# Reciprocal roots, the first transform, a convolution and a pooled mean moved between engines, and the stretches of an image cut elsewhere

## The chip, the cores and the metric

One core of one Trainium2 chip runs the whole program. The metric is device time in microseconds (us) of one execution. The kernel before took 9012.83 us (median of 3 runs, 9000.92 to 9014.3).

## What is computed

Eight images of 192 channels and 48 x 48 points go through four layers, all in float32:

- **Layer 0**: an input projection to 2 x 384 channels, a 3 x 3 depthwise convolution with SiLU, a selective scan over the 2304 points with 16 states a channel (`h = a*h + b`, `y = sum h*c`), a layer norm over the 384 channels, a gate `silu(z)`, an output projection fused with a 1 x 1 convolution, an instance norm over the points, and `x + normed`.
- **Layer 1**: the mean of each channel over the points goes through two small matrices and gives each channel four taps of a masked 3 x 3 convolution.
- **Layer 2**: a layer norm, a 2-D Fourier transform, a small two-layer network with GELU on each frequency, the inverse transform, then a layer norm and a channel MLP with GELU.
- **Layer 3**: a layer norm, a 16 x 16 hypercomplex product over windows of 4 x 4 points, GELU, a projection, a layer norm and a channel MLP.

The products of layer 3 are taken after a Walsh-Hadamard transform over the 16 positions of a window (four steps of sums and differences), with corrections by the windows as they were.

## The kernel before, in words

`Core.together` (lines 223 to 248) makes one block of the program: each engine runs a list of instructions of its own, and a barrier (line 226) ends the block. A block is called a **stretch** here. In a stretch several stages run beside each other. Every stage is a generator for each engine that yields a due time between 0 and 1 before each group of instructions; `merged` (line 47) writes the groups of all stages in order of due time into the one list of that engine. So an engine meets the work in an order fixed at build time, and a wait in one stage holds up what stands behind it of every other.

A scan piece is 8 of the 48 rows (384 points), so six pieces are an image. `opening` (line 1783) has eight stretches: two that set weights up, five that scan pieces 1 to 5 of image 0, and one that scans piece 0 of image 1 and ends image 0's instance norm. `image` (line 1825) has six stretches, called here stretch 1 to 6 of an image. Each runs one slice of layers 1 to 3 of image b beside the scan of one piece of the next image. The eight images make 48 stretches. The last image has no scan beside it, and the one before it has one in five of its stretches. The slices are cut by `CUTS` (line 1742) from the list `UNITS` (line 1739), in which `freq` stands 13 times, once for each chunk of the frequency network: before, stretch 1 has chunks 1 to 3, stretch 2 chunks 4 to 11, stretch 3 chunks 12 and 13. `SHARES`, `LAG`, `BEND`, `SIDE`, `ADDED` and `INSTANCE` (lines 1745 to 1760) place the due times.

Beside a scan (`scan`, line 635: 24 steps, each two states of one third of the channels) run `finish` of the piece before (line 770) and `prepare` of the piece to come (line 476).

- Scan step: ScalarE makes two decays (line 661) in groups of `DG` = 2 steps; VectorE makes the inputs (line 700, after a wait for the PSUM sum of two steps earlier), two scans (line 725), the product with c (line 705) and in the steps that `n_added` picks adds both states (line 710); TensorE adds into PSUM by an identity (line 763, one matmul where VectorE added, else two).
- `prepare`: projection, then the depthwise convolution as nine VectorE instructions for each third (lines 610 and 613) or nine TensorE matmuls by diagonal matrices (line 543). In the opening and in stretch 4 one third goes to TensorE, elsewhere none.
- `finish`: mean, square, `Sqrt` on ScalarE (line 842), reciprocal on VectorE (line 822), gate, output projection. `layer_norm` does `Sqrt` and reciprocal at lines 1142 and 1124.
- `pooled_taps` (line 922, start of stretch 1): load x, add the normed image (line 945), sum over the points on ScalarE (line 962), two small matmuls, taps, eight diagonals (line 968); then the masked convolution (line 1029).
- Stretch 4 ends layer 2, and does `layer_norm` with TensorE transposes (line 1174) and ScalarE copies into windows (line 1150), the forward transform as 16 VectorE instructions (line 1542), the products, and the inverse transform as 16 more.

Of the kernel before, what the change touches and what calls it, by code (L numbers as in the profile page):

```python
# [18 lines left out]
ALU = mybir.AluOpType  # L19
# [3 lines left out]
H = W = 48  # L23
# [119 lines left out]
class Core:  # L143
# [19 lines left out]

    def in_sequence(self, shares, *stages):
# [85 lines left out]
    def even(self):  # L250

        if self.parity:
# [9 lines left out]
             f2=[128, NF, C], proj=[98, 2, C], flip=[96, 1], row_f=[98, 96], row_i=[96, 96], col_f=[96, 96], col_i=[96, 96], ident=[128, 128])  # L262
# [119 lines left out]
def setup_sedenion(k):  # L382

    nc, d = k.nc, k.d
    loaded, w_ready, b_mm, tmp_s, stored, below = k.sems(6)
# [68 lines left out]
    return dict(sync=sync, vector=vector, tensor=tensor)  # L454
# [5 lines left out]
class Piece:  # L460

    def __init__(self, j, x, u, delta, du, bc, acc):
        self.j, self.x, self.u, self.delta, self.du, self.bc, self.acc = j, x, u, delta, du, bc, acc
        self.bc_out = self.delta_done = self.out_mm = None
# [11 lines left out]
def prepare(k, piece, work, loaded, conv_on_pe=True, banks_free=None):  # L476
# [6 lines left out]
    n_dve = ND - 1 if conv_on_pe else ND  # L483
# [5 lines left out]
    CONV = ND  # L489
    XP = ND + ND - n_dve  # L490
    DT = XP + 1
    emptied = ([(copied, m + 1) for m in range(ND)] + [(u_done, 1)] * (ND - n_dve) + [(xp_done, 1)]
# [31 lines left out]
    def tensor(pe):  # L524
# [10 lines left out]
        for tap in range(9 if conv_on_pe else 0):  # L535
            yield .15 + .3 * tap / 9
            if tap == 0:
                pe.wait_ge(copied, ND)
                bank_free(pe, CONV)
                if j in (0, NT - 1):  # L540
                    pe.wait_ge(border, 3 if j == 0 else 1)
            dy, dx = divmod(tap, 3)
            last = nc.tensor.matmul(bank(CONV)[:, 0:TT].rearrange("p (r c) -> p r c", c=W), k.conv_diag[:, tap, :],
                                    k.xin[:, ND - 1, dy:dy + TR, dx:dx + W], start=tap == 0, stop=tap == 8)
            if tap == 8:
                last.then_inc(conv_pe, 1)
# [16 lines left out]
    def scalar(act):  # L563
# [9 lines left out]
        if conv_on_pe:  # L573
            yield .5
            act.wait_ge(conv_pe, 1)
            nc.scalar.activation(piece.u[:, ND - 1, :], bank(CONV)[:, 0:TT], ACT.Silu,
                                 bias=v[:, CONV_B, ND - 1:ND]).then_inc(u_done, 1)
# [54 lines left out]
AHEAD = 2  # L632


def scan(k, piece, before=None, following=None, begun=False, n_added=0):
# [5 lines left out]
    DG = 2  # L641
# [128 lines left out]
def finish(k, piece, work):  # L770

    nc, v = k.nc, k.t["vec384"]
    (mean_mm, cent, sq, var_mm, root, rstd, z_mm, z_done, norm, affine, gate, out_mm, out, stored) = k.sems(14)
# [1238 lines left out]
```

## Time and profile before, and how to read it

| | |
|---|---|
| median of 3 runs | 9012.83 us |
| the profiled execution's own time | 9010.97 us |
| its span, first to last instruction | 9009.2 us |
| mean granted TensorE clock | 0.846 |

Busy time is the time in which an engine ran at least one instruction. PE is TensorE's matmuls, PEld its weight loads, DVE VectorE, ACT ScalarE, POOL GpSimd. A window is a stretch given by its begin and end in us from the start of the span; the ends of the stretches are where the barrier of line 226 lets the engines go on. The opening takes the first 911.9 us, the eight images the rest, and the last image begins at 8319.2 us.

### The profile page before, as it was taken

To read this page: it belongs to the slowest core of one execution; us is meant where nothing else is said; L and a number is where in the kernel's file an instruction comes from. 1 tells how busy PE (TensorE), PEld (TensorE's weight loads), DVE (VectorE), ACT (ScalarE), POOL (GpSimd) and SP (SyncE) were. 2 spreads that over 40 slices of the span, in tenths; PEclk is the share of its full clock that TensorE was granted. 3 is DMA by queue.
4 is the path that set the end of the run, shared out by engine and by line. 5 is a ranking of instruction groups with operands and counts; after the bars stand their busy time and mean duration, and the time that the engine had idled before them with its cause. 6 is when DMAs were issued, how large, how long until landed. Compare 5 with 4: busy or idle time off the path is not lost. (4 is left out here: it accounts for less than half of the span.)

```text
span 9009.2 us, 82429 instructions
## 1 busy us (share of the span) xinstructions
PE 7012.3 (78%) x29178; PEld 4209.4 (47%) x29178; DVE 6984.2 (78%) x10404; ACT 4576.7 (51%) x6985; POOL 1223.4 (14%) x1262
## 2 busy tenths in 40 slices
PE   5666777887779878797787877788777987878769
PEld 3232325753347424563256532565335742456258
DVE  6999789887898778978689878987789887894141
ACT  2444575456644565454753656445664456543421
POOL 1222111111111111111111111111111111110000
PEclk7898788887889878898788978888788987889889
DMA  2222222221221222212112222222212121221010
GB/s 73 72 66 70 59 59 62 58 64 52 57 64 50 66 56 58 67 55 70 46 53 67 60 62 60 58 59 63 56 54 69 48 63 56 58 69 42 23 38 16
DMA packets 195307, 517.63 MB, mean 57 GB/s; under 512 B 16142, under 2 KB 75196, under 8 KB 189212
## 3 DMA queue, kind: packets, MB, share of 16 engines
q1 hardware_dynamic: 194876, 512.11, 20.3%
q8 instruction: 244, 4.00, 0.2%
q14 instruction: 187, 1.52, 0.1%
HBM read 434.20 MB, written 77.86 MB: 57 GB/s over the span
## 5 line engine op out<-in xcount | busy, mean ns | idle before, releaser
L725 DVE TENSOR_TENSOR_SCAN scan_work<-decay,state,scan_work 128x384 f32<-128x384 f32 x2304 | 2210.5, 1000 | 3.3
L763 PE MATMUL psum<-scan_work,ident 128*128 128x384 f32 x3056 | 1487.5, 595 | 871.5 <-DVE scan_work L710 581.2
L755 POOL COPY state<-scan_work 128x2 f32<-128x2 f32 x1152 | 1196.1, 1038 | 6729.0 <-DVE scan_work L725 6729.0
L661 ACT ACTIVATE decay<-delta,A 128x384 f32<-128x384 f32 x2304 | 1227.5, 604 | 575.8 <-DVE scan_work L725 421.4
L700 DVE TENSOR_TENSOR scan_work<-delta_u,b_and_c 128x768 f32<-128x768 f32 x1152 | 1091.1, 947 | 496.7 <-PE psum L763 340.7
L763 PEld LDWEIGHTS psum<-scan_work,ident 128*128 128x128 f32 x3056 | 602.4, 221 | 1502.1 <-DVE scan_work L710 755.1
L705 DVE TENSOR_TENSOR scan_work<-scan_work,b_and_c 128x768 f32<-128x768 f32 x1152 | 1098.3, 953 | 32.8
L1666 PE MATMUL psum<-arena 96*96 96x144 f32 x6016 | 790.7, 291 | 117.2 <-PEq L226 117.2
L1666 PEld LDWEIGHTS psum<-arena 96*96 96x96 f32 x6016 | 772.8, 166 | 183.8 <-issue 161.9
L1401 PE MATMUL psum<-arena,fc_tiles 32*128 32x368 f32 (+1 forms) x2400 | 488.6, 664 | 275.8 <-ACT arena L1434 215.6
L1434 ACT ACTIVATE arena<-psum,fc1b 128x1104 f32<-128x1104 f32 (+1 forms) x400 | 473.1, 1183 | 320.0 <-PE psum L1401 317.6
L613 DVE SCALAR_TENSOR_TENSOR u<-conv_in,conv_w,u 128x384 f32<-128x384 f32 x1032 | 597.0, 607 | 0.1
L1250 DVE TENSOR_TENSOR arena<-psum,arena 96x192 f32<-96x192 f32 x384 | 132.8, 346 | 462.0 <-PE psum L1222 460.9
L661 ACT ACT_TABLE_LOAD x352 | 451.6, 1283 | 18.3 <-DVE scan_work L725 9.0
L1209 PE MATMUL psum<-arena,f 96*128 96x384 f32 x1152 | 429.5, 519 | 22.5 <-ACT arena L1240 17.8
L1401 PEld LDWEIGHTS psum<-arena,fc_tiles 32*128 32x128 f32 x2400 | 166.3, 232 | 571.1 <-ACT arena L1434 406.9
L1209 PE MATMUL psum<-arena,m 96*128 96x384 f32 x1152 | 397.8, 494 | 38.2 <-ACT arena L1240 28.7
L1417 PE MATMUL psum<-arena,fc_tiles 128*32 128x368 f32 (+1 forms) x2400 | 412.0, 597 | 19.2 <-ACT arena L1434 19.2
L1222 PE MATMUL psum<-m,arena 128*96 128x192 f32 x2304 | 419.3, 338 | 8.5 <-DVE arena L1250 8.5
L710 DVE TENSOR_TENSOR scan_work<-scan_work 128x384 f32<-128x384 f32 x776 | 419.0, 540 | 3.3 <-issue 1.8
L1222 PEld LDWEIGHTS psum<-m,arena 128*96 128x96 f32 x2304 | 386.7, 170 | 62.3 <-issue 46.0
L1222 PE MATMUL psum<-f,arena 128*96 128x192 f32 x2304 | 401.0, 332 | 2.0 <-DVE arena L1250 1.8
(166 smaller groups left out, 9405.0 us busy)
## 6 DMA issues: line engine op xcount, KB each, us to landing
b_and_c<-bc_scratch SPq DMA_DIRECT2D x384, 768.0 KB, 5.1
arena<-w_hat_scratch SPq DMA_DIRECT2D x8, 2304.0 KB, 12.9
arena<-w_minus_scratch SPq DMA_DIRECT2D x40, 432.0 KB, 4.0
fused_scratch<-gates SPq DMA_DIRECT2D x48, 288.0 KB, 2.9
arena<-fused_scratch SPq DMA_DIRECT2D x8, 1728.0 KB, 12.8
arena<-in_x SPq DMA_DIRECT2D x8, 1728.0 KB, 13.8
spec_in_scratch<-arena SPq DMA_DIRECT2D x48, 288.0 KB, 3.5
arena<-spec_out_scratch SPq DMA_DIRECT2D x16, 864.0 KB, 10.1
```

The source lines that it names most:

```text
L613: nc.vector.scalar_tensor_tensor(acc, src, wt, acc, ALU.mult, ALU.add).then_inc(conv, 1)
L661: nc.scalar.activation(k.a[:, n % DEEP, sub, :], of.delta[:, m, :], ACT.Exp, scale=k.A[:, at:at + 1]).then_inc(sem, 1)
L700: nc.vector.tensor_tensor(k.hw[:, n % 3, :, :], piece.du[:, m, :].unsqueeze(1).to_broadcast([128, 2, TT]), k.bc[:, p % 2, 0, :, :], ALU.mu ...
L705: nc.vector.tensor_tensor(k.hw[:, n % 3, :, :], k.hw[:, n % 3, :, :], k.bc[:, (n // ND) % 2, 1, :, :], ALU.mult).then_inc(product if n in ...
L725: nc.vector.tensor_tensor_scan(k.hw[:, n % 3, sub, :], k.a[:, n % DEEP, sub, :], k.hw[:, n % 3, sub, :], k.state[:, at:at + 1], ALU.mult, ...
L755: nc.gpsimd.tensor_copy(k.state[:, m * NS + 2 * p:m * NS + 2 * p + 2], k.hw[:, n % 3, :, TT - 1]).then_inc(kept, 1)
L763: last = nc.tensor.matmul(piece.acc[m][:, 0:TT], k.t["ident"][:], k.hw[:, n % 3, sub, :], start=p == 0 and sub == 0, stop=p == NS // 2 - 1 ...
L1209: last = nc.tensor.matmul(k.P[:, n % 2, 0:Q], t[w1][:, kc, m * 128:m * 128 + 128], src[:, kc, 4 * (begin + j):4 * (begin + j) + 4, :].rear ...
L1222: last = nc.tensor.matmul(k.P[0:96, 2 + n % 2, 0:C], k.hid[:, j % 2, m, w * 96:w * 96 + 96], t[w2][:, m, :], start=m == 0, stop=m == NF - 1)
L1401: last = nc.tensor.matmul(k.P[:, t, 0:cols], k.W1[32 * t:32 * t + 32, at:at + 128], k.spec[32 * t:32 * t + 32, c0:c0 + cols], start=True, ...
L1434: nc.scalar.activation(k.fh[:, n % 2, :, 0:cols], k.P[:, 0:TILES, 0:cols], ACT.Gelu, bias=k.t["fc1b"][:, 0:1]).then_inc(gel, 1)
L1666: last = nc.tensor.matmul(k.P[0:96, n % 4, q * NW:q * NW + NW], k.wsed[:, kc, i ^ kk, mo * 96:mo * 96 + 96], k.cw[:, kc, i, :], start=m == ...
```

## The change

- Where `Sqrt` and a VectorE reciprocal made 1/sqrt, ScalarE does `Ln` and `Exp` with scale -0.5 (`finish`, `layer_norm`; the instance norm keeps the old way).
- `layer_norm` with windows: TensorE also multiplies each pair of rows by +-1 matrices (`walsh`), which makes three of the four steps of the forward transform; ScalarE copies 48 results instead of 24, into two buffers; the forward transform is left with 4 VectorE instructions.
- In six stretches of the opening all three thirds of the convolution go to TensorE; 18 diagonals are made once on ScalarE. In an image, the stretch with one third on TensorE is stretch 1 instead of 4.
- Decays come in groups of 3 steps, in a ring of 6 instead of 4; 3 instead of 2 steps are made ahead.
- The pooled mean is summed from the pieces of x in `finish` (two ScalarE copies a piece) and from the mean of the normed image in `instance_norm`; `pooled_taps` no longer passes over the image on ScalarE, its taps don't wait for x, and x is loaded in two halves.
- `CUTS`: stretch 1 has no chunk of the frequency network, stretch 2 has nine, stretch 3 four. The tables of due times are other ones.

```diff
@@ setup_sedenion
+    def scalar(act):
+        for m in range(ND - 1):
+            for tap in range(9):
+                yield .3 + .03 * (9 * m + tap)
+                nc.scalar.activation(k.conv_diagonal(m, tap), k.t["ident"][:], ACT.Copy,
+                                     scale=k.t["conv_w"][:, m * 9 + tap:m * 9 + tap + 1]).then_inc(diagonals, 1)
@@ prepare (n_dve = ND - n_pe)
-        for tap in range(9 if conv_on_pe else 0):
...
+        for third in range(n_pe):
+            m = n_dve + third
+            for tap in range(9):
...
+                last = nc.tensor.matmul(bank(ND + third)[:, 0:TT].rearrange("p (r c) -> p r c", c=W), k.conv_diagonal(m, tap),
+                                        k.xin[:, m, dy:dy + TR, dx:dx + W], start=tap == 0, stop=tap == 8)
+            last.then_inc(conv_pe, 1)
@@ scan
-AHEAD = 2
+AHEAD = ND
-    DG = 2
+    DG = ND
@@ finish
-        yield .45
-        dve.wait_ge(root, 1)
-        nc.vector.reciprocal(rs, rs).then_inc(rstd, 1)
...
-        nc.scalar.activation(rs, bank(VAR)[:, 0:TT], ACT.Sqrt, bias=k.eps[:]).then_inc(root, 1)
+        nc.scalar.activation(rs, bank(VAR)[:, 0:TT], ACT.Ln, bias=k.eps[:]).then_inc(rstd, 1)
+        act.wait_ge(rstd, 1)
+        nc.scalar.activation(rs, rs, ACT.Exp, scale=-.5).then_inc(rstd, 1)
...
+        yield .6
+        for kc in range(2):
+            part = piece.x[:, kc, 0:TT]
+            nc.scalar.activation(part, part, ACT.Copy, scale=1.0 / L, accum_out=k.x_sums[:, kc, j:j + 1]).then_inc(x_mean, 1)
@@ instance_norm, after the reciprocal and the shift
+        dve.wait_ge(ended.x_mean, 2)
+        c.inc(nc.vector.tensor_reduce(k.pool[:], k.x_sums[:], AXX, ALU.add))
+        link(nc.vector.tensor_tensor(k.mv[:, 1, 0:2], k.mv[:, 0, 0:4:2], k.rs[:, 0:2], ALU.mult))
+        dve.wait_ge(rstd, 1)
+        link(nc.vector.tensor_tensor(k.mv[:, 1, 0:2], k.mv[:, 1, 0:2], shift, ALU.add))
+        c.inc(nc.vector.tensor_tensor(k.pool[:], k.pool[:], k.mv[:, 1, 0:2], ALU.add))
+        dve.wait_ge(own, c.n)
@@ pooled_taps
-        sp.dma_start(k.xres, k.d["x"][b].rearrange("(a p) n -> p a n", p=96)).then_inc(loaded, 16)
         sp.dma_start(k.w2, k.d["w2"]).then_inc(w2_in, 16)
+        for mo in range(2):
+            sp.dma_start(k.xres[:, mo, :], k.d["x"][b].rearrange("(a p) n -> p a n", p=96)[:, mo, :]).then_inc(x_in[mo], 16)
...
-            act.wait_ge(x1, mo + 1)
-            nc.scalar.activation(fused[:, mo, :].rearrange("p (r c) -> p r c", c=W), k.x1p[:, mo, 1:H + 1, 1:W + 1],
-                                 ACT.Copy, scale=1.0 / L, accum_out=k.pool[:, mo:mo + 1]).then_inc(pooled, 1)
@@ layer_norm, TensorE, for windows
+                for kc in range(2):
+                    for odd in range(2):
+                        at = kc * C + odd * 96
+                        for w in range(2):
+                            last = nc.tensor.matmul(k.P[0:96, (2 * n + 1) % 4, at:at + 96], dst[:, 2 * n + w, kc * 96:kc * 96 + 96],
+                                                    k.t["walsh"][:, w * odd, :], start=w == 0, stop=w == 1)
@@ forward_transform
-        yield from transform(dve, nc.vector, path, HALVES, done, 0, 1)
+        for m, at in enumerate(HALVES):
+            yield .5 * m
+            butterflies(nc.vector, k.wa, k.yw, BITS[1], at, done)
@@ tables
-CUTS = (0, 7, 15, 22, 28, 45, len(UNITS))
+CUTS = (0, 4, 13, 22, 28, 45, len(UNITS))
-ADDED = (22, 24, 10, 24, 24, 8)
+ADDED = (15, 24, 10, 24, 24, 8)
-CONV_ON_PE = (3,)
+CONV_ON_PE = (0,)
@@ layers_kernel
-        a_all = k.sb("decay", [128, 8 * TT])
+        a_all = k.sb("decay", [128, 12 * TT])
```

## Rows read from the trace of the kernel before

**Rows 1.** The page's first part: busy us of each engine, share, instructions.

```profile
PE 7012.3 (78%) x29178; PEld 4209.4 (47%) x29178; DVE 6984.2 (78%) x10404; ACT 4576.7 (51%) x6985; POOL 1223.4 (14%) x1262
```

**Rows 2.** Windows by stretch: us, busy (instructions) PE, PEld, DVE, ACT, POOL; clock, DMA.

```profile
357.10:466.20 109.10, 71.45 (x174) 33.34 (x174) 107.30 (x129) 52.13 (x84) 25.60 (x25) 0.89 0.22 64
793.00:911.90 118.90, 76.35 (x174) 34.96 (x174) 113.24 (x146) 58.30 (x88) 21.78 (x26) 0.84 0.25 74
4114.20:4326.70 212.50, 153.72 (x476) 66.72 (x476) 147.84 (x226) 108.09 (x169) 28.96 (x28) 0.76 0.23 59
4326.70:4483.30 156.60, 121.47 (x508) 40.66 (x508) 123.47 (x162) 125.16 (x155) 23.64 (x25) 0.82 0.15 47
4483.30:4651.70 168.40, 136.16 (x500) 79.15 (x500) 147.95 (x244) 90.47 (x136) 22.23 (x25) 0.86 0.23 61
4651.70:4836.70 185.00, 127.69 (x518) 85.96 (x518) 173.89 (x241) 84.83 (x148) 31.67 (x26) 0.80 0.24 73
4836.70:4999.00 162.30, 151.93 (x956) 130.03 (x956) 141.32 (x222) 67.08 (x119) 26.37 (x27) 0.97 0.19 55
4999.00:5181.20 182.20, 159.80 (x620) 108.67 (x620) 141.72 (x222) 106.96 (x155) 25.61 (x26) 0.92 0.21 58
8319.20:8463.10 143.90, 95.50 (x364) 41.41 (x364) 26.34 (x66) 52.55 (x81) 0.57 (x3) 0.74 0.16 38
8463.10:8544.10 81.00, 65.15 (x400) 18.63 (x400) 0.00 (x0) 44.69 (x48) 0.00 (x0) 0.89 0.02 5
8544.10:8654.50 110.40, 82.21 (x364) 53.59 (x364) 33.10 (x96) 28.16 (x43) 0.00 (x0) 0.81 0.14 29
```

**Rows 3.** Groups by line, whole span: busy us, mean ns, idle before and releasers.

```profile
L763 PE MATMUL psum<-scan_work,ident 128*128 128x384 f32 x3056 | 1487.5, 595 | 871.5 <-DVE scan_work L710 581.2 <-DVE scan_work L705 289.0
...
L700 DVE TENSOR_TENSOR scan_work<-delta_u,b_and_c 128x768 f32<-128x768 f32 x1152 | 1091.1, 947 | 496.7 <-PE psum L763 340.7 <-PEq L226 131.1 <-issue 16.8
...
L613 DVE SCALAR_TENSOR_TENSOR u<-conv_in,conv_w,u 128x384 f32<-128x384 f32 x1032 | 597.0, 607 | 0.1
...
L1542 DVE TENSOR_TENSOR arena<-arena 96x1152 f32<-96x1152 f32 x256 | 332.4, 1346 | 37.4 <-ACT arena L1623 35.8 <-ACT arena L1150 1.7
...
L1174 PE MATMUL psum<-ident,arena 96*96 96x96 f32 x1152 | 177.6, 326 | 162.4 <-DVE arena L1132 161.4
...
L822 DVE RECIPROCAL scan_rstd<-scan_rstd 128x384 f32<-128x384 f32 x48 | 121.3, 2528 | 0.0
L543 PE MATMUL psum<-conv_in,conv_diagonals 128*128 128x384 f32 x270 | 120.2, 549 | 8.2 <-ACT conv_in L571 8.2
...
L596 ACT ACT_TABLE_LOAD x48 | 61.6, 1283 | 0.9
```

**Rows 4.** Groups of ACT in stretch 2 of image 3, 4326.7 to 4483.3 us.

```profile
L1434 ACT ACTIVATE arena<-psum,fc1b 128x1104 f32<-128x1104 f32 x32 | 37.8, 1181 | 23.6 <-PE psum L1401 23.3
L661 ACT ACTIVATE decay<-delta,A 128x384 f32<-128x384 f32 x48 | 25.6, 604 | 0.4 <-PEq L226 0.3
...
L661 ACT ACT_TABLE_LOAD x11 | 14.1, 1283 | 0.2
```

**Rows 5.** Timeline in stretch 1 of image 3, ACT: start us, us, instruction.

```profile
4146.81 0.58 ACT L842 ACTIVATE scan_rstd<-psum,eps 128x384 f32<-128x384 f32 x1 [1.21 <-PE psum L796]
4147.41 1.28 ACT L661 ACT_TABLE_LOAD   x1
...
4148.71 2.13 ACT L661 ACTIVATE decay<-delta,A 128x384 f32<-128x384 f32 x4
```

**Rows 6.** Windows of three frequency chunks at a stretch's end: alone, and beside a scan.

```profile
8428.60:8462.80 34.20, 29.23 (x150) 7.86 (x150) 0.00 (x0) 18.12 (x19) 0.00 (x0) 0.75 0.00 0
4274.00:4326.70 52.70, 40.76 (x167) 12.08 (x166) 16.74 (x21) 36.00 (x42) 1.05 (x3) 0.69 0.05 16
```

**Rows 7.** Timeline of the last image's stretch 1, which begins at 8319.2 us.

```profile
8330.28 5.03 DVE L945 TENSOR_TENSOR arena<-arena 96x2304 f32<-96x2304 f32 x2 [15.80 <-DMA arena<-in_x]
...
8344.25 2.21 PE L1029 MATMUL psum<-arena 96*96 96x384 f32 x3 [2.61 <-ACT arena L968]
```

More of the change, by code:

```diff
@@ L473, in fetch, with prepare @@
     return dict(sync=sync)
-def prepare(k, piece, work, loaded, conv_on_pe=True, banks_free=None):
+def prepare(k, piece, work, loaded, n_pe=1, banks_free=None):
     nc, v = k.nc, k.t["vec384"]
@@ L572, in scalar @@
                                  bank(m)[:, 0:n_tok].rearrange("p (r c) -> p r c", c=W), ACT.Copy).then_inc(copied, 1)
[L573 to L577, printed above, removed]
+        for third in range(n_pe):
+            yield .5 if n_pe == 1 else .2 + .4 * (third + 1) / n_pe
+            act.wait_ge(conv_pe, third + 1)
+            nc.scalar.activation(piece.u[:, n_dve + third, :], bank(ND + third)[:, 0:TT], ACT.Silu,
+                                 bias=v[:, CONV_B, n_dve + third:n_dve + third + 1]).then_inc(u_done, 1)
         for m in range(n_dve):
@@ L772, in finish @@
     nc, v = k.nc, k.t["vec384"]
-    (mean_mm, cent, sq, var_mm, root, rstd, z_mm, z_done, norm, affine, gate, out_mm, out, stored) = k.sems(14)
-    piece.out_mm, piece.out, piece.stored = out_mm, out, stored
+    (mean_mm, cent, sq, var_mm, rstd, z_mm, z_done, norm, affine, gate, out_mm, out, stored, x_mean) = k.sems(14)
+    piece.out_mm, piece.out, piece.stored, piece.x_mean = out_mm, out, stored, x_mean
     j, y, sz, fo, rs = piece.j, k.y, k.sz, k.fo, k.y_rstd
     MEAN, VAR, Z, OUT = 0, 1, 2, 2 + ND
-    emptied = [(cent, ND), (root, 1)] + [(z_done, m + 1) for m in range(ND)] + [(out, 1), (out, 2)]
+    emptied = [(cent, ND), (rstd, 1)] + [(z_done, m + 1) for m in range(ND)] + [(out, 1), (out, 2)]
     def bank(use):
@@ L982, in tensor @@
         last.then_inc(t_mm, 1)
[L983 removed]
+        yield .15
         pe.wait_ge(tvec, 1)
@@ L1074, in layer_norm @@
     nc, rows = k.nc, k.t["rows"]
-    root, rinv, norm, merge = k.sems(4)
+    rstd, norm, merge = k.sems(3)
     if windows is not None:
@@ L1141, in scalar @@
         act.wait_ge(merge, 6)
-        nc.scalar.activation(k.rs[:], k.rs[:], ACT.Sqrt, bias=k.eps[0:96, :], scale=1.0 / C).then_inc(root, 1)
+        nc.scalar.activation(k.rs[:], k.rs[:], ACT.Ln, bias=k.eps[0:96, :], scale=1.0 / C).then_inc(rstd, 1)
+        act.wait_ge(rstd, 1)
+        nc.scalar.activation(k.rs[:], k.rs[:], ACT.Exp, scale=-.5).then_inc(rstd, 1)
         if windows is not None:
@@ L1168, in tensor @@
             pe.wait_ge(norm, 2 * n + 2)
-            if n >= 4:
-                pe.wait_ge(copied, (n - 3) * (1 if windows is None else 2))
+            if windows is None and n >= 4:
+                pe.wait_ge(copied, n - 3)
+            if windows is not None and n >= 2:
+                pe.wait_ge(copied, 4 * (n - 1))
             for kc in range(2):
@@ L1775, in piece_streams @@
         streams.append(fetch(k, b, piece, loaded))
-        aux.append(prepare(k, piece, work, loaded, conv_on_pe, None if ended is None else (ended.out, 2)))
+        aux.append(prepare(k, piece, work, loaded, n_pe, None if ended is None else (ended.out, 2)))
     if scanned is not None:
```

137 lines of the change are left out of this document (67 added, 70 removed).

## The prediction

> **What bounds the kernel now.** I read the page's first part, then the windows by stretch, then the groups by line. The first part shows no single bound: TensorE and VectorE are each busy for 78% of the span [rows 1]. The share hides stages with different limits, so the windows are the view to read [rows 2]. Its rows are a stretch of the opening, the opening's last one, the six stretches of image 3, and the first three of the last image, which has no scan. In the opening VectorE is busy 107.3 of 109.1 us: it is the bound, and what it loses there comes off the time. In an image, stretch 4 is VectorE's too (173.9 of 185.0, 94%) and stretch 5 TensorE's (151.9 of 162.3, 94%). Stretches 1 to 3 belong to neither: 212.5, 156.6 and 168.4 us with VectorE at 147.8, 123.5 and 148.0. What holds them is the chain of the later layers, which takes 143.9, 81.0 and 110.4 us by itself, threaded through engines that also serve the scan. Stretch 1 is the worst, 65 us above its busiest VectorE time. The groups by line then give the prices [rows 3].
>
> **The change, part by part.**
>
> *Opening.* In six stretches 18 convolution instructions of 0.607 us leave VectorE (two of them are a cheaper form; I take 10.7 us) and one reciprocal of 2.53 us [rows 3]: 107.3 falls to 94.1. TensorE gets 18 matmuls of 0.445 (120.2 over 270) to 0.549 us, 8 to 10 us, and stands at about 81. So VectorE stays the bound. At its present 98% the stretch would be 96 us; but the convolution, till now VectorE work that could not starve it, becomes a chain through TensorE and ScalarE to the delta at the stretch's end, and three thirds must pass before x_proj. I take 99, so -10, in five stretches -50 (ends -13 and -5). The sixth ends in the instance norm, whose tail keeps some of it: -8. The weights' stretches get 18 short ScalarE copies beside an idle ScalarE, and one more load: +1. Sum **-57**.
>
> *Stretch 1 of an image.* Three chunks go. That piece is visible at the end of the stretch: 34.2 us alone, 52.7 beside a scan [rows 6]. The pool's pass goes too: alone, x has landed and been added at 16.1 us from the stretch's begin, the masked convolution begins at 25.0 [rows 7], and only the additions stay ahead of it: -9 alone. Beside a scan the additions wait for their place in VectorE's list, so I count little of it there. VectorE loses the reciprocal and nine convolution instructions (-2.5 and -5.4): 140. TensorE loses 24 for the chunks (65.2 over 8, times 3), and gains 5 for the convolution and 4 for seven scan matmuls (0.595 each) since VectorE adds fewer states: about 139. The chain alone becomes 143.9 - 34.2 - 9 + 1 = 102. Ends: VectorE's 140, and 212.5 - 52.7 + 5 = 165. The nearest row is stretch 3 before (110.4 alone, 148.0, 136.2, and 168.4 long); with less of chain and VectorE I take 154: **-58**.
>
> *Stretch 2.* One chunk more: 10.1 us alone (81.0 over 8), 19.6 beside a scan (156.6 over 8). ScalarE is busiest here, 125.2. Groups of three decays make 8 bursts instead of 12, and the decays' 11 table loads [rows 4] should be 7, with four fewer back to GELU: 8 times 1.283, -10. The chunk brings 4 times 1.181 and two copies, +5.6; `finish` brings an `Exp`, a load and two short copies, +3. So ScalarE does not grow, TensorE grows by 8 to 130, VectorE falls to 121. I take **+2** (ends -8 and +20).
>
> A table switch is one load of 1.283 us here: the root ends at 4147.39, the load runs from 4147.41 and the next activation starts at 4148.71 [rows 5]. The Trainium skill (ScalarE: Activation LUTs, "What ACT_TABLE_LOAD costs") prices a switch at about 2.66 us, a load plus a drain of 1.38; the trace does not show the drain, and by the page stretch 2 would be an estimated 11 us shorter than I say, 77 us over seven images.
>
> *Stretch 3.* Two chunks more: 20.2 alone, 31 to 39 beside a scan, against 20 us in which VectorE is now idle. VectorE 145.5, TensorE 152 of it. I take **+17** (ends 0 and +39), nearer the lone price since the scan's own work does not grow.
>
> *Stretch 4.* Twelve butterflies of 1.346 us go from VectorE (-16.2), the reciprocal (-2.5), and a third of the convolution comes back (+5.4): 173.9 to 160.6. TensorE gets 96 matmuls of 0.154 us (177.6 over 1152), +15, less 5 for the convolution: 138. The chain does not get shorter: twelve butterflies less, but the transposes' phase is longer by as much, with twice the ScalarE copies. As VectorE sets this stretch, and at 94%, it would be 171; I take 173: **-12** (ends 0 and -14).
>
> *Stretches 5 and 6.* A reciprocal less, 2.5 us of VectorE, where TensorE is busy for 94% and 88%; the mean in the instance norm adds six tiny dependent instructions at stretch 6's end. **-2** each (ends -4 and +1).
>
> *Queues.* SP loads x in two halves behind the small weights that it used to follow: x begins to land one issue later and its first half sooner, and only the additions wait for it. The sums' first store leaves stretch 2 for the big one at the head of stretch 3, where the chunks cover it; the last store before the inverse rows carries four chunks instead of two, and its added time I put at 1 us, inside stretch 3's ends. On ScalarE the added copies of x stand before the gate's activations: 2 times 0.6 us at most [rows 4], late for VectorE only in `finish`, and covered by scan steps there. POOL moves nothing but three short fills.
>
> *Roots.* The 80 pairs of `Ln` and `Exp` cost ScalarE an activation and at most one load more than `Sqrt`, some 1.9 us; the reciprocal that they replace took 2.5 of VectorE in 48 of them. In a layer norm with its tiny reciprocal the load lies bare: +1 where no scan covers it. The row behind "one load more": all 48 `Ln` of `prepare` load a table though an `Exp` stands right before them [rows 3]. The Trainium skill (ScalarE: Activation LUTs, "Table sets: the hidden batching unit") has both functions in one set, one load for the pair; the trace disagrees 48 times of 48, and by the page the sum would be lower by up to 80 loads, an estimated 100 us of ScalarE, little of it on the path.
>
> *Sum.* An image with a scan: -58 + 2 + 17 - 12 - 2 - 2 = -55; seven of them -385, of which I take back 2 for the one whose last stretch has no scan. The last image, alone: stretch 1 -34 - 9 + 1, stretch 2 +10, stretch 3 +20 and +1, stretches 4 and 6 +1 each: -9. With the opening -57 - 383 - 9 = **-449** from the profiled execution's own 9011 us: **8562**. That execution is 2 us under the median of the runs, 9012.8, which changes nothing here.
>
> **The rivals.**
>
> 1. *The chunks only change places.* If a chunk costs in stretches 2 and 3 what it costs beside a scan, stretch 1 gains 47.7, stretch 2 pays 19.6 and stretch 3 35: +7 instead of -39. For it: a chunk hands work between TensorE and ScalarE at each step, and both serve the scan. Against it: stretch 3 has 20 idle VectorE us. 9011 - 57 - 9 - 7 x 9 = **8882**.
>
> 2. *The chunks fit.* If the two in stretch 3 fill idle time and it stays at 168, with stretch 1 at 149 (VectorE's 140 at stretch 4's 94%), an image is -63 + 2 - 12 - 4 = -77: **8406**. For it: stretches 4 and 5 show that 94% can be had. Against it: TensorE's 152 would be 90% of stretch 3.
>
> 3. *Slower: TensorE's list takes the place of VectorE's.* TensorE's added work ends wholly on the path and what VectorE saves is waited away: the scan's input already waits 340.7 us in all for TensorE's sums [rows 3]. The price: 59 us in the opening (108 matmuls of 0.549), 118 for the 768 of the transform (0.154 each), 7 x 7 for chunks that cost as in rival 1: 9011 + 59 + 118 + 49 - 9 = **9228**. It decides from the point where TensorE is busy for some 94% in the opening and in stretch 4, as in stretch 5 today; my terms leave it at about 82 and 80%.
>
> **How the numbers follow.** The forecast has 0.58, its own range 8430 to 8690: the ends per image, not all on one side at once, are worth some 19 us either way. Rival 2 has 0.20, rival 1 0.17, rival 3 0.04, and 0.01 is left for no change. To hold 8 in 10 the range takes in most of rival 2's neighbourhood and a part of the way to rival 1: 8370 to 8730. A difference under 0.2%, 18 us, can't be told from none here; every case but rival 3 is well beyond it: faster 0.95, same 0.01, slower 0.04.
>
> **What would show it.** Right: opening stretches of 96 to 102 us with VectorE still above 92%; stretch 1 at 145 to 165; stretch 3 at 175 to 195; stretch 4 at 170 to 177 with 20 butterflies instead of 32. Wrong: an opening stretch with VectorE under 88% (the chain through TensorE holds it), stretch 3 above 200 (rival 1) or under 172 (rival 2), a longer idle time of the scan's inputs on TensorE's sums than 341 us with a longer span (rival 3), or `Exp` after `Ln` without a load.

## The result, and the profile after

The median of three runs is 8777.27 us (8773.7 to 8780.63) against 9012.83: ratio 0.9742, 95% interval 0.972 to 0.9764. That is faster, as forecast, but by 236 us where 449 were forecast, and outside the range. The profiled execution took 8780.63 us (span 8778.8, mean granted clock 0.867).

| | before | after | forecast |
|---|---|---|---|
| opening, eight stretches | 911.9 | 866.2 | -57 |
| stretch 1, mean of six images | 211.8 | 168.0 | -58 |
| stretch 2 | 157.7 | 167.7 | +2 |
| stretch 3 | 168.1 | 193.0 | +17 |
| stretch 4 | 185.2 | 177.8 | -12 |
| stretch 5 | 162.4 | 159.1 | -2 |
| stretch 6 | 182.7 | 174.6 | -2 |
| last image | 690.0 | 690.1 | -9 |

The means are over the windows of images 0 to 5, which are alike. Such an image became 27.7 us shorter, where 55 were forecast; six of them are 166 of the span's 230 us. The opening gave 45.7, image 6, with a scan in five stretches, 18, and the last image nothing. The times of an image and of its stretches in the text below are these means; the fences show image 3.

The page's first part, after (before: [rows 1]):

```profile
PE 7083.3 (81%) x31028; PEld 4350.4 (50%) x31028; DVE 6665.1 (76%) x10103; ACT 4611.1 (53%) x7399; POOL 1094.9 (12%) x1262
```

The windows by stretch, after, in the order and with the columns of [rows 2], and the last image's stretch 4 behind them:

```profile
351.10:452.50 101.40, 81.40 (x210) 41.10 (x210) 96.35 (x110) 57.48 (x92) 20.43 (x25) 0.89 0.24 69
756.20:866.20 110.00, 84.46 (x210) 41.98 (x210) 102.51 (x131) 63.68 (x96) 22.59 (x26) 0.81 0.28 80
3984.70:4153.30 168.60, 127.81 (x358) 61.65 (x358) 137.00 (x208) 86.03 (x151) 26.53 (x28) 0.84 0.29 75
4153.40:4321.70 168.30, 129.31 (x558) 42.52 (x558) 120.89 (x161) 130.27 (x165) 21.73 (x25) 0.82 0.14 42
4321.70:4514.60 192.90, 156.88 (x600) 86.05 (x600) 145.75 (x242) 102.49 (x154) 20.86 (x25) 0.84 0.22 55
4514.60:4691.90 177.30, 131.27 (x692) 95.49 (x692) 160.05 (x236) 90.27 (x176) 25.07 (x26) 0.87 0.29 76
4691.90:4850.90 159.00, 151.20 (x956) 129.70 (x956) 138.64 (x221) 65.06 (x122) 23.00 (x27) 0.96 0.20 56
4850.90:5025.40 174.50, 154.38 (x620) 106.37 (x620) 139.65 (x224) 105.93 (x159) 18.73 (x26) 0.93 0.21 61
8088.80:8190.00 101.20, 68.59 (x214) 34.58 (x215) 26.12 (x65) 32.73 (x62) 0.56 (x3) 0.74 0.24 54
8189.90:8279.70 89.80, 70.98 (x450) 20.38 (x450) 0.00 (x0) 51.48 (x55) 0.00 (x0) 0.92 0.00 1
8279.70:8415.70 136.00, 103.76 (x464) 60.09 (x464) 33.01 (x95) 40.86 (x57) 0.00 (x0) 0.77 0.12 27
8415.80:8543.90 128.10, 88.63 (x584) 78.36 (x584) 41.13 (x75) 31.37 (x82) 0.00 (x0) 0.84 0.20 51
```

VectorE's busy times came out close to their forecasts: 96.4 us in the opening (94.1 forecast), 137.0 in stretch 1 (140), 120.9 in stretch 2 (121), 145.8 in stretch 3 (145.5), 160.1 in stretch 4 (160.6). TensorE's in stretch 1 is 127.8 where 139 was forecast. Alone, stretch 1 takes 101.2 us, where 102 were worked out. What differs is how long a stretch with a scan is beside those numbers: stretch 1 is 31 us above its busiest engine and 67 above its own chain.

The groups by line of after, shapes apart, whole span (before: [rows 3]):

```profile
L712 DVE TENSOR_TENSOR scan_work<-delta_u,b_and_c 128x768 f32<-128x768 f32 x1152 | 1091.3, 947 | 524.2 <-PE psum L775 430.4 <-PEq L231 67.6 <-issue 18.0
...
L1568 DVE TENSOR_TENSOR arena<-arena 96x1152 f32<-96x1152 f32 x160 | 207.9, 1346 | 44.3 <-ACT arena L1650 27.0 <-ACT arena L1166 17.3
...
L1200 PE MATMUL psum<-walsh,arena 96*96 96x96 f32 x1536 | 152.5, 254 | 0.0
...
L608 ACT ACT_TABLE_LOAD x48 | 61.6, 1283 | 0.9
...
L853 ACT ACT_TABLE_LOAD x48 | 61.6, 1283 | 0.9
```

The scan's input (line 712, before line 700) now waits 430.4 us for TensorE's sums instead of 340.7. The butterflies are 160 instead of 256. Lines 608 and 853 come back below.

### The profile page after: what moved, and what is told of

Read it like the earlier page. It is cut to its first block and busy times, and to the rows that moved or that the text cites. A ratio compares the mean times of both kernels' runs of the same rounds, so it can differ in the third digit from the quotient of the medians.

```text
span 8778.8 us, 86251 instructions
## 1 busy us (share of the span) xinstructions
PE 7083.3 (81%) x31028; PEld 4350.4 (50%) x31028; DVE 6665.1 (76%) x10103; ACT 4611.1 (53%) x7399; POOL 1094.9 (12%) x1262
## 5 line engine op out<-in xcount | busy, mean ns | idle before, releaser
L767 POOL COPY state<-scan_work 128x2 f32<-128x2 f32 x1152 | 1069.4, 928 | 6640.0 <-DVE scan_work L737 6640.0
L712 DVE TENSOR_TENSOR scan_work<-delta_u,b_and_c 128x768 f32<-128x768 f32 x1152 | 1091.3, 947 | 524.2 <-PE psum L775 430.4
L673 ACT ACTIVATE decay<-delta,A 128x384 f32<-128x384 f32 x2304 | 1206.1, 602 | 376.2 <-DVE scan_work L737 237.3
L1427 PE MATMUL psum<-arena,fc_tiles 32*128 32x368 f32 (+1 forms) x2400 | 437.3, 625 | 336.5 <-ACT arena L1460 280.8
L625 DVE SCALAR_TENSOR_TENSOR u<-conv_in,conv_w,u 128x384 f32<-128x384 f32 x936 | 539.4, 605 | 0.1
L1427 PEld LDWEIGHTS psum<-arena,fc_tiles 32*128 32x128 f32 x2400 | 145.4, 217 | 622.7 <-ACT arena L1460 481.0
L1235 PE MATMUL psum<-arena,f 96*128 96x384 f32 x1152 | 405.2, 501 | 4.6 <-ACT arena L1173 4.6
L1443 PE MATMUL psum<-arena,fc_tiles 128*32 128x368 f32 (+1 forms) x2400 | 394.4, 574 | 5.0 <-ACT arena L1460 5.0
L722 DVE TENSOR_TENSOR scan_work<-scan_work 128x384 f32<-128x384 f32 x727 | 393.2, 541 | 1.4
L1248 PEld LDWEIGHTS psum<-f,arena 128*96 128x96 f32 x2304 | 374.9, 163 | 29.1 <-issue 18.7
## 6 DMA issues: line engine op xcount, KB each, us to landing
arena<-in_x SPq DMA_DIRECT2D x16, 864.0 KB, 10.7
```

The costliest lines, as they stand in the source:

```text
L625: nc.vector.scalar_tensor_tensor(acc, src, wt, acc, ALU.mult, ALU.add).then_inc(conv, 1)
L673: nc.scalar.activation(k.a[:, n % DEEP, sub, :], of.delta[:, m, :], ACT.Exp, scale=k.A[:, at:at + 1]).then_inc(sem, 1)
L712: nc.vector.tensor_tensor(k.hw[:, n % 3, :, :], piece.du[:, m, :].unsqueeze(1).to_broadcast([128, 2, TT]), k.bc[:, p % 2, 0, :, :], ALU.mu ...
L767: nc.gpsimd.tensor_copy(k.state[:, m * NS + 2 * p:m * NS + 2 * p + 2], k.hw[:, n % 3, :, TT - 1]).then_inc(kept, 1)
L1235: last = nc.tensor.matmul(k.P[:, n % 2, 0:Q], t[w1][:, kc, m * 128:m * 128 + 128], src[:, kc, 4 * (begin + j):4 * (begin + j) + 4, :].rear ...
L1248: last = nc.tensor.matmul(k.P[0:96, 2 + n % 2, 0:C], k.hid[:, j % 2, m, w * 96:w * 96 + 96], t[w2][:, m, :], start=m == 0, stop=m == NF - 1)
```

## The experiments

A ratio is against the kernel before on the same chip. Unless said otherwise an edit is made to the changed kernel.

**The tables and the cut, undone and alone.** First, the changed kernel with all tables of before (`CUTS` and due times, and the convolution's third again in stretch 4); then the kernel before with the new tables.

```diff
 e1_old_cuts, to the changed kernel
-CUTS = (0, 4, 13, 22, 28, 45, len(UNITS))
+CUTS = (0, 7, 15, 22, 28, 45, len(UNITS))
-CONV_ON_PE = (0,)
+CONV_ON_PE = (3,)
 and SHARES, LAG, BEND, SIDE, ADDED, INSTANCE of before; e2_new_cuts_alone: the reverse, to the kernel before
```

> The changed kernel with the cuts, the due times and the stretch of TensorE's third as they were before; all else of the change stays. Theory A (a chunk beside a scan costs as much wherever it stands, so the cut is worth next to nothing): the time stays within 40 us of the changed kernel's 8777, stretch 1 at 200 to 212 us, stretch 2 at 155 to 160, stretch 3 at 164 to 168. Theory B (the cut gains some 39 us an image as the forecast had it, and the shortfall lies in other parts): about 9050, seven times 39 us above 8777.

> The kernel before with nothing changed but the cuts, the due times and the stretch of TensorE's third. Theory A: within 60 us of 9013, with stretch 1 shorter by 35 to 45 us and stretches 2 and 3 together longer by 35 to 45. Theory B: 8740, seven times 39 us below 9013.

Measured: 9114.35 us, ratio 1.0098 (1.0078 to 1.0119), and 9109.35 us, ratio 1.0103 (1.0085 to 1.012). Each half of the change, without the other, is 1.0% slower than the kernel before. So neither theory stands. Windows of the changed kernel with the old tables, stretches 1, 2, 3 and 6:

```profile
4142.70:4350.80 208.10, 147.15 (x476) 64.82 (x476) 145.19 (x224) 101.88 (x169) 28.60 (x28) 0.79 0.24 60
4350.90:4518.70 167.80, 122.88 (x508) 41.82 (x509) 121.13 (x161) 118.82 (x154) 23.77 (x25) 0.78 0.14 44
4518.60:4700.20 181.60, 142.83 (x500) 82.62 (x500) 145.64 (x242) 88.82 (x140) 24.85 (x25) 0.82 0.21 56
...
5049.10:5234.90 185.80, 160.42 (x620) 110.19 (x620) 139.70 (x224) 103.64 (x157) 24.75 (x26) 0.91 0.20 57
```

Windows of the kernel before with the new tables, stretches 1 to 3:

```profile
4163.70:4345.30 181.60, 133.22 (x358) 64.55 (x358) 139.79 (x210) 87.47 (x148) 27.28 (x28) 0.77 0.27 69
4345.30:4528.30 183.00, 140.14 (x558) 45.34 (x558) 123.54 (x162) 136.03 (x165) 20.88 (x25) 0.77 0.14 39
4528.30:4721.40 193.10, 157.55 (x600) 85.31 (x600) 148.28 (x244) 102.95 (x149) 21.86 (x25) 0.84 0.21 55
```

In the first, stretches 2 and 3 have the chunks of before and ScalarE is less busy than before (118.8 for 125.2 us in stretch 2), and yet they are 11 and 13 us longer than in [rows 2]. VectorE and ScalarE are both less busy there (in stretch 3 ScalarE has four instructions more, 140 for 136, at 88.8 us for 90.5), and TensorE has as many. What differs besides is the order in which the lists have them, and the granted clock, 0.78 for 0.82 and 0.82 for 0.86. Whether the lower clock is cause or effect of the longer stretch these rows can't tell.

**The groups of decays.** The suspect was the groups of three, so they were set back to two, under the new tables and under the old.

```diff
 e6_groups_of_two; e7_old_cuts_groups_of_two: the same in e1_old_cuts
-AHEAD = ND
+AHEAD = 2
-    DG = ND
+    DG = 2
```

> The changed kernel with the decays in groups of two again, a ring of four, two steps ahead; cuts and due times stay the new ones. Theory A (bursts of six activations between the frequency network's steps hold up the chain of TensorE and ScalarE): stretch 2 falls by 5 to 10 us, stretch 3 by 5 to 10, the time is 8600 to 8710. Theory C (the new due times fit the groups of three, and either grouping is good with the tables found for it): 8800 to 8950, with stretches 2, 3 and 6 longer by 5 to 10 each.

> Old cuts and old due times as in the first run of this study (9114 us), and the decays in groups of two as well. That run's stretches 2, 3, 5 and 6 were longer than the kernel before's by 10, 13, 5 and 4 us. If the groups of three made them so, all four go back to within 3 us of the kernel before (158, 168, 162, 183): 8860 to 8920. If the other parts (roots by Ln and Exp, the copies of x, the third of the convolution) made them so, they stay: 9080 to 9130.

Measured: 8924.5 us (0.9899, 0.9881 to 0.9917) and 8934.03 us (0.9911, 0.9892 to 0.9929). With the other two runs this is a square. An image with a scan, sum of its six mean stretches:

| | old tables | new tables |
|---|---|---|
| groups of two | 1065.8 | 1063.9 |
| groups of three | 1092.8 | 1040.2 |

The tables are worth 52.6 us an image with groups of three, and 1.9 with groups of two. The groups of three cost 27.0 under the old tables and bring 23.7 under the new. Windows with groups of two under the new tables, stretches 2, 3 and 6:

```profile
4213.20:4396.50 183.30, 135.48 (x558) 44.99 (x558) 121.29 (x161) 138.37 (x171) 22.50 (x25) 0.79 0.13 38
4396.50:4589.20 192.70, 158.09 (x600) 85.36 (x600) 145.69 (x242) 105.56 (x156) 22.61 (x25) 0.84 0.21 55
...
4929.10:5110.30 181.20, 158.76 (x620) 107.89 (x620) 139.61 (x224) 109.84 (x162) 18.02 (x26) 0.92 0.21 59
```

and with groups of two under the old tables, stretches 1 to 3, and the last image's stretch 1:

```profile
4056.40:4268.10 211.70, 155.98 (x476) 67.21 (x476) 145.16 (x224) 105.35 (x171) 27.26 (x28) 0.76 0.23 59
4268.10:4427.80 159.70, 124.52 (x508) 41.69 (x508) 121.18 (x161) 127.91 (x161) 24.32 (x25) 0.80 0.15 47
4427.80:4595.70 167.90, 137.68 (x500) 78.99 (x500) 145.60 (x242) 91.75 (x142) 22.84 (x25) 0.85 0.23 61
...
8249.00:8382.90 133.90, 94.72 (x364) 41.59 (x364) 26.11 (x65) 50.85 (x80) 0.57 (x3) 0.76 0.19 41
```

The last four rows hold the change without the new tables and the groups of three. Under the old tables the pooled mean and the reciprocal bring 1.2 us in stretch 1 beside a scan (211.8 to 210.6, means) and 10.0 alone (143.9 to 133.9).

Under the new tables the same parts are worth more there. The kernel before with the new tables takes 181.2 us in stretch 1 (mean), and the changed kernel with groups of two 167.4. So of 44 us some 31 came with the tables alone, and 14 only with the tables and the other parts together. The waits of VectorE in stretch 1 of the kernel before with the new tables show a part of it (engine, names and line, releaser: idle us in all, times, longest):

```profile
DVE arena L945 <- DMA arena<-in_x: 10.8, 1, 10.8
```

There VectorE's list stands still until x has landed; in the changed kernel, where x comes in two halves, no such wait is in that stretch.

**One chunk at a time.** Ten chunks in stretch 2 and three in stretch 3; then one in stretch 1 and eight in stretch 2.

```diff
 e13_ten_and_three
-CUTS = (0, 4, 13, 22, 28, 45, len(UNITS))
+CUTS = (0, 4, 14, 22, 28, 45, len(UNITS))
 e14_one_eight_four
+CUTS = (0, 5, 13, 22, 28, 45, len(UNITS))
-SHARES = ((3.4, 35.8, 25, 33.5, 16.6, 5.7),
+SHARES = ((3.4, 35.8, 25, 33.5, 16.6, 9, 0),
```

> The changed kernel with ten chunks in stretch 2 and three in stretch 3, due times as they are. If a chunk costs in each stretch what it costs alone (10 to 13 us): stretch 2 at 177 to 181, stretch 3 at 180 to 183, the time 8760 to 8795. If it costs what the mean chunk of a stretch 2 took beside a scan (19 us): stretch 2 at 186, stretch 3 at 174. If the places in the lists matter more than the work: stretch 3 falls by under 6 while stretch 2 grows by 10 or more, 8800 to 8850.

> The changed kernel with one chunk in stretch 1, eight in stretch 2, four in stretch 3; only the share of the new stage in stretch 1 is added. If a chunk costs in each stretch what it costs alone: stretch 1 at 178 to 182, stretch 2 at 155 to 158, the time 8760 to 8800. If stretch 1 has idle time for it (VectorE is busy for 137 of its 168 us): stretch 1 at 168 to 173, 8690 to 8740. If a chunk at the end of stretch 1 costs what the three cost there before (17.6 each): 185, 8805 to 8840.

Measured: 8803.06 us (0.9778, 0.9762 to 0.9794) and 8904.64 us (0.9892, 0.9875 to 0.9908). Stretches 2 and 3 with ten and three chunks; then, with one and eight, stretch 2 of image 2 and stretches 1 and 2 of image 3:

```profile
4163.90:4347.20 183.30, 139.68 (x608) 46.37 (x608) 121.23 (x161) 133.86 (x169) 21.72 (x25) 0.80 0.13 38
4347.20:4528.60 181.40, 149.85 (x550) 84.18 (x550) 145.74 (x242) 97.38 (x148) 21.73 (x25) 0.84 0.23 59
```

```profile
3166.00:3330.30 164.30, 122.64 (x508) 40.62 (x508) 121.04 (x161) 119.79 (x155) 24.02 (x25) 0.80 0.15 43
...
4035.30:4220.60 185.30, 133.81 (x408) 63.81 (x408) 137.32 (x208) 92.69 (x158) 25.88 (x28) 0.82 0.28 68
4220.60:4392.20 171.60, 128.81 (x508) 42.95 (x508) 120.95 (x161) 119.79 (x155) 23.62 (x25) 0.78 0.14 42
```

A chunk is worth 17.6 us in stretch 1 (168.0 to 185.6), 12.4 in stretch 3 (193.0 to 180.6), and in stretch 2 it costs 14.6 to add the tenth (167.7 to 182.3) but taking the ninth away gives only 0.9 (166.8). That mean is of two lengths: 164.3 to 164.4 us in four images and 171.6 in two, 3.4 us less and 3.9 more than with nine. Eight chunks under the due times made for nine are far from the 157.7 us of eight under their own in the kernel before. Of the three cuts, the change's is the best under these due times, which were made for it.

**The parts outside the cut.** `Sqrt` and reciprocal back; the forward transform back on VectorE; one third of the convolution instead of three on TensorE in the opening; a third on TensorE in stretch 4 as well as 1.

```diff
 e8_sqrt_back (also in layer_norm)
-        nc.scalar.activation(rs, bank(VAR)[:, 0:TT], ACT.Ln, ...)
-        nc.scalar.activation(rs, rs, ACT.Exp, scale=-.5)
+        nc.scalar.activation(rs, bank(VAR)[:, 0:TT], ACT.Sqrt, ...)
+        nc.vector.reciprocal(rs, rs)
 e9_transform_back: no walsh matmuls, 24 copies
-            butterflies(nc.vector, k.wa, k.yw, BITS[1], at, done)
+        yield from transform(dve, nc.vector, path, HALVES, done, 0, 1)
 e11_opening_one_third, in opening
-n_pe=ND
+n_pe=1
 e12_third_in_stretch_4_too
-CONV_ON_PE = (0,)
+CONV_ON_PE = (0, 3)
```

> The changed kernel with Sqrt and the VectorE reciprocal again in the gate's norm and in the layer norms. If the reciprocal's 2.5 us count only where VectorE is the bound (six stretches of the opening, stretch 4 of seven images): 8790 to 8815. If they count in every stretch: 8880 to 8900. If the Exp and its table load on ScalarE cost more than they save: 8700 to 8765.

> The changed kernel with the whole forward transform on VectorE again (16 instructions, no matmuls by the signs, 24 copies). VectorE gets 16 us more in stretch 4 and the last image's stretch 4 goes back from 128 to 118. If VectorE bounds stretch 4: 177.8 becomes 187 to 193 there and the time 8830 to 8875. If stretch 4 is held by the phase of transposes, copies and the weights' load as much: 178 to 183 there, 8765 to 8805.

> The changed kernel with one third of the convolution on TensorE in the opening, as before; VectorE gets 10.7 us back in six stretches. If VectorE is the bound there: stretches of 106 to 108 us with VectorE at 97 to 98%, 8808 to 8825. If the chain through TensorE and ScalarE already held them at 101: 102 to 104 us, 8780 to 8795.

> The changed kernel with one third of the convolution on TensorE in stretch 4 as well as in stretch 1. VectorE loses 5.4 us in stretch 4 and TensorE gets 18 instructions. If VectorE bounds stretch 4 (160 of 178, 12 of the rest the wait for the copies): 172 to 174 there, 8740 to 8760. If the copies' phase holds it: 176 to 179, 8765 to 8790.

Measured: 8791.6 us (0.9759, 0.9741 to 0.9776), 8810.0 us (0.9768, 0.9747 to 0.9789), 8829.28 us (0.9787, 0.9765 to 0.981) and 8788.35 us (0.975, 0.973 to 0.9769). By the medians, undoing the first three costs 14, 33 and 52 us, but the intervals of the first two overlap that of the change, so the stretches carry the reading. A stretch of the opening with the reciprocal back, then one with a single third on TensorE:

```profile
351.10:454.60 103.50, 79.42 (x210) 39.88 (x210) 98.56 (x111) 55.90 (x90) 18.92 (x25) 0.89 0.25 68
```

```profile
355.60:464.20 108.60, 78.05 (x174) 35.73 (x174) 105.00 (x128) 54.93 (x90) 24.33 (x25) 0.80 0.22 64
```

There VectorE's 2.2 us are 2.1 of the stretch, and its 8.7 us are 7.2 (6.1 over the means of the five, 101.3 to 107.4). So VectorE's work shows in the stretch nearly one for one. Stretch 4 with the transform back on VectorE, then with the added third on TensorE, then with the reciprocals back:

```profile
4543.30:4728.00 184.70, 122.32 (x500) 83.48 (x500) 175.35 (x248) 84.62 (x152) 26.98 (x26) 0.80 0.27 73
```

```profile
4508.50:4684.20 175.70, 138.49 (x710) 98.81 (x710) 155.70 (x227) 90.23 (x176) 25.61 (x26) 0.88 0.27 77
```

```profile
4512.50:4694.50 182.00, 134.19 (x692) 96.93 (x692) 162.91 (x238) 88.47 (x173) 26.51 (x26) 0.85 0.28 74
```

There 15.3 us more of VectorE lengthen the stretch by 5.9 (177.8 to 183.7, means), 4.4 less shorten it by 1.4 (176.4), and 2.9 more lengthen it by 4.1 (181.9). None is one for one; VectorE's waits, below, make up the difference.

**Two waits in stretch 4.** In the changed kernel VectorE's longest single idle time of stretch 4, by the view of waits (engine, names and line, releaser: idle us in all, times, longest), is

```profile
DVE scan_work L717 <- issue: 12.0, 1, 12.0
```

It stands where the forward transform's wait for the 48 window copies is written into the list, ahead of scan instructions. The timeline of the last image's stretch 4 (start, us, instruction, in brackets the wait before it) shows another wait:

```profile
8491.04 0.30 SPq L1607 DMA_DIRECT2D arena<-w_hat_scratch  x1
8491.09 5.16 DVE L1568 TENSOR_TENSOR arena<-arena 96x1152 f32<-96x1152 f32 x4 [17.27 <-ACT arena L1166]
...
8504.03 2.20 PE L1642 MATMUL psum<-arena 96*96 96x144 f32 x8 [13.66 <-DMA arena<-w_hat_scratch]
```

The products' weights are loaded into space that the layer norm uses, and leave when its last copy is made, at 8491.04. The 16 VectorE instructions of before covered the load (there all 56.1 us that the products waited in the eight images were put down to VectorE); the four left end at 8496.3, and the products wait until 8504.0. So e3 moves the first wait to its first use, e4 lets the load go once the transposes have read the space, e5 does both.

```diff
 e3_wait_moved, forward_transform
-        after(dve, before, "channels")
         for m, at in enumerate(HALVES):
             yield .5 * m
+            if m == 0:
+                after(dve, before, "channels")
 e4_early_weights, forward_transform and layer_norm
-        after(sp, before, "stored", "channels")
+        after(sp, before, "stored", "normed", "low_read")
+        if windows is not None:
+            ready["low_read"] = (tr, 8)
```

> The changed kernel with VectorE's wait for all window copies put behind the first due time of the forward transform instead of ahead of it, so that scan instructions stand before it in VectorE's list. If that wait is what leaves VectorE idle for 12.0 us in stretch 4, the idle time goes and stretch 4 falls by 6 to 12 us in seven images: 8695 to 8735. If the idle time only moves to a later wait in that stretch (the weights' load, the products), the time stays at 8770 to 8785.

> The changed kernel with the load of the transformed weights issued as soon as their place is free (layer norm done, residual stored, the first four groups of transposes read) instead of after all window copies. If the load is what the products wait for, the last image's stretch 4 falls from 128 to 116 to 121 us, and the stretch 4 of the others by 0 to 8: 8715 to 8770. If the transform or the copies are late by themselves, the last image's stretch 4 stays at 126 to 129.

> The changed kernel with both: VectorE's wait for the window copies behind its due time, and the weights loaded early. Either alone took 1.6 and 0 us off stretch 4. If each was covered by the other (the wait leaves VectorE idle, the load makes the products late), both together take 4 to 10 us off stretch 4 in seven images and 8 off the last: 8695 to 8740. If stretch 4 is held by something else (the phase of transposes and copies, TensorE), 0 to 2 us there: 8750 to 8770.

Measured: 8766.41 us (0.9718, 0.9701 to 0.9735), 8774.66 us (0.9727, 0.9711 to 0.9743), and both 8745.16 us (0.9701, 0.9681 to 0.9721). The first two intervals overlap the change's (0.972 to 0.9764), and that of both touches its edge. The load was worth nothing beside a scan, and 8.2 us in the last image (128.1 to 119.9). Both together take 1.4 us off stretch 4 (177.8 to 176.4, means) and 8.5 off the last image's. That one with both:

```profile
8387.80:8507.40 119.60, 87.81 (x584) 77.51 (x584) 41.13 (x75) 31.39 (x82) 0.00 (x0) 0.87 0.22 55
```

The run e3 did not take the first wait away. In stretch 4 of image 3 the same 12.0 us now stand directly before the first butterfly, as a wait for the window copies; the second line is the longest single wait of VectorE in that stretch in the kernel before, the third in the run with the transform back, which has 24 copies:

```profile
DVE arena L1568 <- ACT arena L1166: 12.0, 1, 12.0
```

```profile
DVE arena L1542 <- ACT arena L1623: 2.5, 1, 2.5
```

```profile
DVE scan_work L717 <- issue: 4.2, 1, 4.2
```

The length of the stretch goes with this wait from image to image: 174.5 us where it is 9.2 (images 0, 1, 4 and 6 of e3), 177.2 where it is 12.0. All waits of VectorE in stretch 4 of image 3 sum to 10.1 us before, 16.3 after, 8.3 with the transform back, 18.9 with the added third and 18.0 with the reciprocals back. With its busy time that is about 1 us short of the stretch in each of the five. So VectorE's list sets stretch 4, after the change with this one long wait in it. The change took 13.8 us of work from the list and put 6.2 us of waits into it.

**The better parts together.** With both waits changed, `Sqrt` and reciprocal were put back where no VectorE bound stands against it: in `finish` in stretches 2 and 3, and in the layer norms of the last image.

```diff
 e10_best_parts, on e5_both
+                nc.scalar.activation(rs, bank(VAR)[:, 0:TT], ACT.Sqrt if root else ACT.Ln, ...)
+            if root: nc.vector.reciprocal(rs, rs)
+            root = n in (1, 2)          # finish; in the last image: every layer_norm
```

> The run before with Sqrt and reciprocal again in the gate's norm of stretches 2 and 3 and in the layer norms of the last image, where the run with all of them back was faster: 4.1, 0.8 and about 6 us. If these are properties of the stretches, 35 to 42 us below the run before it (8660 to 8730). If the 4.1 us of stretch 2 was the order of the lists and not the extra table load, it may not come back: 5 to 12 us below.

Measured: 8727.01 us, ratio 0.9679 (0.966 to 0.9699), the lowest median of all kernels here, 50 us under the change, with an interval that does not reach the change's. It is 18 us under e5_both, between the two expectations. From e5_both it comes by the seven stretches 2 (167.1 to 165.3 each); its interval and e5_both's overlap.

## Why the prediction was wrong

**The step that failed is the price of the recut (the new `CUTS` with their tables) in stretches 1 to 3**, the terms -58, +2 and +17. Their sum was -39 us an image; measured were -43.8, +10.0 and +24.9, together -8.9. That is 30 us an image, some 210 over seven, the size of the whole shortfall of 213; the other misses cancel. Rival 1, chunks that only change places, had +7 there and 8882 us; the truth lies between it and the forecast, nearer to it in these stretches. With groups of two decays, old tables to new (e7 to e6), the three stretches change by -43.2, +23.2 and +25.3, together +5, near the +7 of rival 1. The groups of three then take 15.1 us off stretch 2 (182.8 to 167.7).

- *Stretch 1.* The prediction named the nearest row, stretch 3 of the kernel before at 168.4 us, and took 14 us off it for "less of chain and VectorE". The stretch is now 168.0. The chain alone (101.2 for 102) and VectorE (137.0 for 140) were right and TensorE is less busy than forecast, and yet the stretch lies above the upper end, 165. A chunk is worth 17.6 there, as the end had it (52.7 over 3), so of three chunks' 52.7 some 9 us were given back by the convolution's third, the scan matmuls and the new due times, where 5 were allowed. Which of them did was not tried. That the length came out at the nearest row is a match of two different mixes, and may be luck. In image 3 VectorE's waits in the stretch fell from 54 us to 29, but the longest of those left, for ScalarE's copies behind the masked convolution, grew from 9.6 us:

```profile
DVE bn_parts L1081 <- ACT arena L1056: 16.6, 5, 6.2
```

- *Stretch 3.* The price per chunk was short: 12.4 measured beside a scan, and 12.8 alone (136.0 less 110.4, over 2), where 10.1 was taken from stretch 2's mean of eight.
- *Stretch 2.* +10.0 for +2, inside its ends. The decays' table loads fell from 11 to 8, not 7, and those back to GELU stayed at 14, where four fewer were forecast, so ScalarE grew by 5 us instead of not at all. ScalarE's loads for GELU in stretch 2 of image 3 before, and its groups there after (before: [rows 4]):

```profile
L1434 ACT ACT_TABLE_LOAD x14 | 18.0, 1283 | 0.3
```

```profile
L1460 ACT ACTIVATE arena<-psum,fc1b 128x1104 f32<-128x1104 f32 x36 | 42.5, 1180 | 23.3 <-PE psum L1427 23.2
L673 ACT ACTIVATE decay<-delta,A 128x384 f32<-128x384 f32 x48 | 25.1, 602 | 0.1
L1460 ACT ACT_TABLE_LOAD x14 | 18.0, 1283 | 0.5 <-PEq L231 0.3
L673 ACT ACT_TABLE_LOAD x8 | 10.3, 1283 | 0.1
```

**A step that was missing: the due times and the groups as one.** The prediction gave the groups of three a price only by table loads in stretch 2, and the new tables none. The square shows that together they carry some 155 us of the 236: with groups of two under the old tables the time is 8934, with both it is 8777. Under the old tables the groups of three lose time. That ScalarE writes the six decays of three steps in a row ahead of whatever else stands in its list fits this. So do the waits in stretch 2 of image 3: under the old tables VectorE waits 13.0 us for ScalarE's copies of the convolution's input with groups of three and 7.0 with two, under the new 5.8 and 12.4. But which instruction is late first was not followed; it stays open, and so does which of the new tables it takes, since they were only changed together.

**Right, or right in kind.**

- *Opening.* VectorE stays the bound at 95%; -7.7 a stretch, forecast -10, ends -13 and -5. VectorE saved 11.0 us instead of 13.2: the 18 convolution instructions are 8.7 us of its busy time (the run with one third), not 10.7, the reciprocal 2.2 and not 2.5. The groups of three, which had no price here, cost some more: with groups of two the same stretches take 99.9 us (e6, mean) and the opening 856.0.
- *Stretch 4.* -7.4, forecast -12, inside the ends. VectorE sets the stretch, as the prediction said, and its work fell by 13.8 us, as worked out. The step that failed is "at 94%": the prediction kept the busy share of before, but the change itself makes VectorE wait 12.0 us for the window copies, and the share is 90%.
- *Pooled mean.* Under the old tables little beside a scan (1.2) and -9 alone (10.0), both with the reciprocal: as forecast. Under the new tables the same parts come with 13.8 us in stretch 1 (e2 to e6), which the prediction did not have.
- *Last image.* Stretch 1 was right (-42.7 for -42), but stretch 3 took +25.6 for +21, and stretch 4 +10.0 for +1: the weights' load that the shorter transform no longer covers. The prediction's list of queues did not have this load on it.
- *Stretch 6.* -8.1 for -2; with groups of two under the new tables it is 181.2, so 6.6 came with the groups of three.
- *Rival 3.* TensorE did not become the bound. Half of the sign that was named for it came, a longer wait of the scan's input for TensorE's sums (340.7 to 430.4 us), but with a shorter span, not a longer one. So the longer wait by itself does not tell a bound of TensorE.
- *Roots.* The prediction held the trace's rows against the Trainium skill (ScalarE: Activation LUTs, "Table sets: the hidden batching unit"), which has `Exp` and `Ln` in one set. The trace after bears the rows out: in `finish` each of the 48 `Exp` that directly follow an `Ln` loads a table (line 853), as all 48 `Ln` of `prepare` do (line 608).

## What to carry to other kernels

Where a stretch is well above its busiest engine and its own chain, less of either need not shorten it: take nothing off the nearest stretch unless a wait in the trace shows that it is held by what is saved, and widen the range. A change of the order of lists built ahead of time (due times, group sizes) is a term by itself, of the size of the whole forecast here, and two such edits have to be tried as a square, since the groups of three lose time under the old tables and gain under the new. Where one engine's list sets a stretch, add up its work and its waits apart: a change that takes work from the list can put a wait into it, as the window copies did in stretch 4, and a busy share of before does not hold after. When work is shortened, look for the transfer that it used to cover.

## What was not expected of the hardware

One list of instructions has two lengths within one execution. The run with eight chunks in stretch 2 takes 164.3 us there in image 2 at a granted clock of 0.80, and 171.6 in image 3 at 0.78, with VectorE and ScalarE busy alike and TensorE's matmuls 6.2 us longer (122.64 and 128.81). So the stretch and TensorE's time grow by nearly the same (7.3 and 6.2 us), although TensorE is busy for only 75% of it; whether the clock makes the stretch longer or a longer stretch the clock lower is not shown. A stretch there has a spread of some 7 us that no edit makes.

A float32 matmul by a +-1 matrix stands in the trace as two matmul instructions: 768 are in the program, 1536 in the row of line 1200. So the transform's term in stretch 4 was too small from the start: 152.5 us over eight images are 19.1 each, where 15 were taken. The convolution's matmuls stand as two each as well: the opening's stretch has 210 matmul records for 174, where the prediction counted 18 more. Its 8 to 10 us (9.95 measured) came out by luck, since a record was busy for 0.34 us (18.4 over 54) where 0.445 or more was taken. The transposes stand as one each, so counts from the code can't be carried from the one to the other.

An `Exp` behind an `Ln` on the same engine, nothing between them, costs a load of 1.283 us every time here. That makes the root 2.53 us less of VectorE for an activation and one load more of ScalarE, and its worth depends on the stretch: a gain of 2.2 us for each stretch of the opening, a loss of 1.8 (e10_best_parts) to 4.1 (e8_sqrt_back) in stretch 2, both means in a stretch whose length varies by itself.
